# First layer norm in two parts: four token tiles ahead of the first attention, twelve inside it

### What does this kernel compute?

```python
def _layernorm(x, axis=-1, eps=1e-05):
    m = jnp.mean(x, axis=axis, keepdims=True)
    v = jnp.var(x, axis=axis, keepdims=True)
    return (x - m) / jnp.sqrt(v + eps)

x = x + _L0_xattn_ref(_layernorm(x), ctx_512, Wq, Wkv_expand, Wout)  # 16 heads of 16, causal, 32 queries x 32 keys
x = x + _L0_attn_ref(_layernorm(x), ...)    # 16 heads of 128, one shared key and value head
x = x + _L0_ffn_ref(_layernorm(x), ...)     # 16 blocks, 4 used by each token
x = x + _L1_xattn_ref(_layernorm(x), ...)   # latent attention over 257 keys
x = x + _L1_attn_ref(_layernorm(x), ...)    # grouped attention
x = x + _L1_ffn_ref(_layernorm(x), ...)     # 8 experts, the best one for each token
```

### Which lines change?

The order of the loads changes: first quarter of x, constants, query weight, key and value weight, context, then the other three quarters, then the output weight, which has a semaphore of its own (`got_ao`), waited for by TensorE ahead of the first output product. In the front block VectorE now takes the statistics of the first four tiles alone and makes their factors; ScalarE makes the three bf16 tables, and TensorE runs four of the products that nobody reads. In the first attention the roots over 16 tiles and six unread products at its start are gone. VectorE takes the statistics of tiles 4 to 7 at the end of pipeline step -1, and at the end of step 0 those of tiles 8 to 15 and the factors of tiles 4 to 15. The second caller of `small_attention` passes empty lists and is as before.

```diff
--- before.py
+++ after.py
@@ -194,7 +194,7 @@
         engine.wait_ge(semaphore, count)
 
 
-def small_attention(nc, name, scope, moments, x_sb, consts, ident, ident16, causal16, made, loaded, cross, w,
+def small_attention(nc, name, scope, moments, x_sb, consts, ident, ident16, causal16, made, loaded, out_loaded, rest, cross, w,
                     ctx32=None, beside=None, background=None):
 
 
@@ -239,7 +239,8 @@
     scores_made, scores_out, shifted_ready, exps_ready = (sem(n) for n in ("scores_made", "scores_out", "shifted_ready", "exps_ready"))
     probs_turned, probsT_ready = sem("probs_turned"), sem("probsT_ready")
     probs_ready, o_made, oT_ready, out_made, x_ready = (sem(n) for n in ("probs_ready", "o_made", "oT_ready", "out_made", "x_ready"))
-    dve_roots, dve_next, taken, dve_s1, dve_s2 = (sem(n) for n in ("dve_roots", "dve_next", "taken", "dve_s1", "dve_s2"))
+    dve_roots, dve_next, taken, rest_taken, dve_s1, dve_s2 = (
+        sem(n) for n in ("dve_roots", "dve_next", "taken", "rest_taken", "dve_s1", "dve_s2"))
 
     with nc.Block() as block:
 
@@ -252,8 +253,6 @@
                 for n in range(products):
                     nc.tensor.matmul(ps_o[:, :], ident, consts[:, 0:512], start=True, stop=True)
 
-            if cross:
-                keep_busy(6)
             for s, n in loaded:
                 pe.wait_ge(s, n)
 
@@ -326,6 +325,9 @@
                 last.then_inc(o_made, 1)
 
             def finish(t):
+                if isinstance(t, int) and t == 0:
+                    for s, n in out_loaded:
+                        pe.wait_ge(s, n)
                 pe.wait_ge(oT_ready, t + 1)
                 for c in range(KC):
                     if cross:
@@ -454,8 +456,6 @@
             s1, s2 = Link(dve, dve_s1, 1), Link(dve, dve_s2, 2)
             for s, n in made:
                 dve.wait_ge(s, n)
-            if cross:
-                moments.roots(dve, dve_roots, EPS_LN)
 
             def queries_out(t):
                 dve.wait_ge(qk_made, t + 1)
@@ -530,6 +530,15 @@
                     residual(i - 1)
                 if isinstance(i, int) and i == -1 and not cross:
                     moments.roots(dve, dve_roots, EPS_LN, 1.0, LAST, x_sb)
+                if isinstance(i, int) and i in (-1, 0):
+                    for got, tiles in rest[i + 1]:
+                        dve.wait_ge(got, 16)
+                        for t in tiles:
+                            last = moments.take(t, x_sb[:, t, :])
+                if isinstance(i, int) and i == 0 and rest[1]:
+                    last.then_inc(rest_taken, 1)
+                    dve.wait_ge(rest_taken, 1)
+                    moments.roots(dve, dve_roots, EPS_LN, 1.0, range(rest[0][0][1][0], TILES))
 
             run_steps(dve, step, -2, TILES, 2, TILES - 3)
 
@@ -1979,7 +1988,7 @@
         a_kv = sb1("a_kv", [P, 1, 2 * DIM])
         a_o = sb1("a_o", [P, KC, DIM])
         ctx32 = sb1("ctx32", [P, TILES, P])
-        got_a = sem("got_a")
+        got_a, got_ao = sem("got_a"), sem("got_ao")
         b_q = sb1("b_q", [P, KC, HEADS * DH])
         b_kv = sb1("b_kv", [P, KC, 2 * DH])
         b_o = sb1("b_o", [P, HEADS, DIM])
@@ -1990,7 +1999,9 @@
         def chunks(ap):
             return ap.rearrange("(c p) n -> p c n", p=P)
 
-        with nc.Block() as block:
+        first_taken, first_roots = sem("first_taken"), sem("first_roots")
+        with ExitStack() as first, nc.Block() as block:
+            unread = scope("first", first)[1]("unread")
 
             @block.sync
             def _(sp):
@@ -1999,14 +2010,13 @@
 
                 load_x(0)
                 sp.dma_start(consts[:, :], d["consts"]).then_inc(got_consts, 16)
-                load_x(x_part)
                 sp.dma_start(a_q[:, :, :], chunks(d["a_wq"])).then_inc(got_a, 16)
                 for half in (slice(0, CTX), slice(CTX, 2 * CTX)):
                     sp.dma_start(a_kv[half, 0, :], d["a_wkv"]).then_inc(got_a, 16)
                     sp.dma_start(ctx32[half, :, :], d["ctx32"].rearrange("c (t k) -> c t k", t=TILES)).then_inc(got_a, 16)
-                load_x(2 * x_part)
-                load_x(3 * x_part)
-                sp.dma_start(a_o[:, :, :], chunks(d["a_wo"])).then_inc(got_a, 16)
+                for n in range(x_part, TILES, x_part):
+                    load_x(n)
+                sp.dma_start(a_o[:, :, :], chunks(d["a_wo"])).then_inc(got_ao, 16)
 
             @block.gpsimd
             def _(pool):
@@ -2016,17 +2026,27 @@
             @block.vector
             def _(dve):
                 nc.vector.memset(zeros[:, :], 0.0).then_inc(zeros_made, 1)
-                for t in range(TILES):
-                    if t % x_part == 0:
-                        dve.wait_ge(got_x[t // x_part], 16)
-                    moments.take(t, x_sb[:, t, :])
-                    if t == x_part - 1:
-                        dve.wait_ge(got_consts, 16)
-                        nc.vector.tensor_copy(sel16[:, :], consts[0:16, C_SEL:C_SEL + 1024]).then_inc(made16, 1)
-                        nc.vector.tensor_copy(ident16[:, :], ident).then_inc(made16, 1)
-                        nc.vector.tensor_copy(causal16[:, :].rearrange("p (h k) -> p h k", h=HEADS // 2),
-                                              consts[:, C_CAUSAL:C_CAUSAL + SEQ].unsqueeze(1).to_broadcast([P, HEADS // 2, SEQ]))\
-                          .then_inc(made16, 1)
+                dve.wait_ge(got_x[0], 16)
+                for t in range(x_part):
+                    last = moments.take(t, x_sb[:, t, :])
+                last.then_inc(first_taken, 1)
+                dve.wait_ge(first_taken, 1)
+                dve.wait_ge(got_consts, 16)
+                moments.roots(dve, first_roots, EPS_LN, 1.0, range(x_part))
+
+            @block.scalar
+            def _(act):
+                act.wait_ge(got_consts, 16)
+                nc.scalar.copy(ident16[:, :], ident).then_inc(made16, 1)
+                nc.scalar.copy(causal16[:, :].rearrange("p (h k) -> p h k", h=HEADS // 2),
+                               consts[:, C_CAUSAL:C_CAUSAL + SEQ].unsqueeze(1).to_broadcast([P, HEADS // 2, SEQ])).then_inc(made16, 1)
+                nc.scalar.copy(sel16[:, :], consts[0:16, C_SEL:C_SEL + 1024]).then_inc(made16, 1)
+
+            @block.tensor
+            def _(pe):
+                pe.wait_ge(got_consts, 16)
+                for n in range(4):
+                    nc.tensor.matmul(unread[:, :], ident, consts[:, 0:512], start=True, stop=True)
 
         def load_bc(sp):
             sp.dma_start(b_g[:, :], d["b_g"]).then_inc(got_b, 16)
@@ -2051,7 +2071,9 @@
         phase = ExitStack()
         with phase:
             small_attention(nc, "xattn0", lambda n: scope(n, phase), moments, x_sb, consts, ident, ident16[:, :], causal16[:, :],
-                            [(got_consts, 16), (made16, 3)], [(got_a, 96)], True,
+                            [(got_consts, 16), (made16, 3)], [(got_a, 80)], [(got_ao, 16)],
+                            [[(got_x[1], range(x_part, 2 * x_part))],
+                             [(got_x[n], range(n * x_part, n * x_part + x_part)) for n in (2, 3)]], True,
                             {"q": a_q, "k": a_kv[:, :, 0:DIM], "v": a_kv[:, :, DIM:2 * DIM], "o": a_o}, ctx32, scale_b, load_bc)
 
         phase = ExitStack()
@@ -2128,7 +2150,7 @@
         phase = ExitStack()
         with phase:
             small_attention(nc, "attn1", lambda n: scope(n, phase), moments, x_sb, consts, ident, ident16[:, :], causal16[:, :],
-                            [], [(got_e, 7 * 16)], False, {"q": e_q, "k": e_k, "v": e_v, **e_bias}, background=load_ups_and_downs)
+                            [], [(got_e, 7 * 16)], [], [[], []], False, {"q": e_q, "k": e_k, "v": e_v, **e_bias}, background=load_ups_and_downs)
         release_semaphores()
 
         phase = ExitStack()
```

### Where does the old version spend its time?

One profiled execution on the slowest core, in us unless ns is written; L12 is line 12 of the kernel. 1 busy time (PEld: TensorE's weight loads), 2 busy tenths in 40 slices (PEclk: granted clock), 3 DMA queues, 4 the chain that ended last, 5 costly groups with the idle time before them and its releaser, 6 DMA issues. The chain is left out here.

```text
span 1318.1 us, 33017 instructions
## 1 busy us (share of the span) xinstructions
PE 1224.0 (93%) x12817; PEld 947.0 (72%) x12818; DVE 773.1 (59%) x1978; ACT 523.5 (40%) x1506; POOL 227.5 (17%) x297
## 2 busy tenths in 40 slices
PE   3999899999999689999979999999879998899997
PEld 1777688887888469887957777777558886646664
DVE  3788755544554455553257888888848998402221
ACT  0666454334443212211045555556515664112221
POOL 0500000000000000000145455555200000032222
PEclk9999999999999889999589999999988998699999
DMA  8200000000000057000001111111165000122221
GB/s 259 97 0 0 1 1 1 0 0 0 0 0 0 1 136 199 0 0 13 21 11 50 51 48 37 36 48 49 35 222 179 0 0 20 53 78 36 41 45 13
DMA packets 54224, 58.79 MB, mean 45 GB/s; under 512 B 12176, under 2 KB 46096, under 8 KB 53520
## 3 DMA queue, kind: packets, MB, share of 16 engines
q1 hardware_dynamic: 50080, 53.67, 14.4%
q0 software_dynamic: 4080, 4.22, 1.6%
HBM read 48.38 MB, written 10.41 MB: 45 GB/s over the span
## 5 line engine op out<-in xcount | busy, mean ns | idle before, releaser
L1481 ACT ACTIVATE xattn_exps<-xattn_ps_s,xattn_top 128x256 f32<-128x256 f32 x256 | 117.8, 474 | 77.3 <-DVE xattn_top L1546 77.3
L597 PEld LDWEIGHTS attn_ps_q<-attn_xnT,w_b_q 128*128 128x128 f32 x1024 | 118.8, 193 | 12.6 <-issue 12.6
L649 PE MATMUL attn_ps_out<-w_b_o,attn_oT 128*128 128x256 f32 x512 | 116.5, 387 | 9.0 <-ACT attn_oT L718 5.5
L597 PE MATMUL attn_ps_q<-attn_xnT,w_b_q 128*128 128x128 f32 x1024 | 123.4, 277 | 0.0
L649 PEld LDWEIGHTS attn_ps_out<-w_b_o,attn_oT 128*128 128x128 f32 x512 | 98.3, 195 | 24.0 <-issue 6.4
L1070 POOL TENSOR_TENSOR fold_last_cos<-raw_last,all_consts 64x64 f32<-64x64 f32 x1 | 0.3, 313 | 566.5 <-POOLq L882 566.5
L696 ACT COPY attn_qT<-attn_ps_q 128x512 f32<-128x512 f32 x64 | 38.0, 594 | 148.3 <-PE attn_ps_q L597 148.3
L1553 DVE STREAM_TRANSPOSE xattn_expsT<-xattn_exps 128x1024 f32<-128x1024 f32 x64 | 79.4, 1241 | 21.0 <-ACT xattn_exps L1481 21.0
L1543 DVE TENSOR_REDUCE xattn_raw_top<-xattn_ps_s 128x4 f32<-128x1024 f32 x64 | 77.8, 1215 | 15.9 <-PE xattn_ps_s L1392 15.7
L1417 PE MATMUL xattn_ps_o<-all_d_b,xattn_ctxT 128*128 128x256 f32 x256 | 63.4, 404 | 17.3 <-POOL xattn_ctxT L1321 17.1
L1392 PE MATMUL xattn_ps_s<-xattn_kT,xattn_qT 64*32 64x256 f32 x2048 | 69.9, 382 | 3.1 <-ACT xattn_exps L1481 3.1
(11 more groups left out here) (304 smaller groups left out, 2552.3 us busy)
## 6 DMA issues: line engine op xcount, KB each, us to landing
xattn_inverse<-xattn_inverse_rows SPq DMA_DIRECT2D x32, 256.0 KB, 4.1
all_c<-in_ctx SPq DMA_DIRECT2D x64, 64.0 KB, 1.9
moe_gate<-in_f_gate SPq DMA_DIRECT2D x8, 512.0 KB, 8.0
moe_up<-in_f_up SPq DMA_DIRECT2D x8, 512.0 KB, 7.9
moe_down<-in_f_down SPq DMA_DIRECT2D x8, 512.0 KB, 9.5
sorted_x<-all_zeros SPq DMA_DIRECT2D x1, 2944.0 KB, 14.1
experts_x_in<-sorted_x SPq DMA_DIRECT2D x23, 128.0 KB, 2.3
all_x<-in_x SPq DMA_DIRECT2D x4, 512.0 KB, 9.3
```

Source lines behind the costliest of these rows:

```text
L597: last = nc.tensor.matmul(ps_q[g % 2][:, h * P:(h + 1) * P], wq[:, c, head * DH:(head + 1) * DH], xnT[u][:, c, :], start=(c == 0), stop=(c ...
L649: last = nc.tensor.matmul(ps_out[:, 0:DIM], oT[:, h, :, :].rearrange("p b q -> p (b q)"), wo[:, h, :], start=(h == 0), stop=(h == HEADS - 1))
L1481: nc.scalar.activation(exps[g % 2][:, nkeys * k:nkeys * (k + 1)], ps_s[g % 2][:, nkeys * k:nkeys * (k + 1)], ACT.Exp, bias=top[u][:, n:n + ...
```

### How long did it take before?

| | us |
|---|---|
| median of 3 runs | 1324.23 (1317.57 to 1327.89) |
| the profiled execution | 1319.93, span 1318.1 |
| TensorE busy in the span | 1224.0 (93%) |
| VectorE busy in the span | 773.1 (59%) |
| ScalarE busy in the span | 523.5 (40%) |

### Faster or slower?

The kernel needs nearly the same time, 0.46% less.

| | median, us | runs |
|---|---|---|
| before, run beside the change | 1318.39 (1314.68 to 1327.92) | 16 |
| after | 1314.29 (1308.14 to 1321.32) | 16 |

The ratio is 0.9954, with a 95% interval of 0.9936 to 0.9971: 0.0046 x 1318.39 = 6.1 us faster (3.8 to 8.4). The profiled execution took 1314.38 us, span 1312.6 (before: 1318.1).

The account below looks back on a forecast made before the run. It took the first attention's start to shift all later stages, with VectorE pacing the pipeline there. Its terms, -13.7 for the start, +6 for late VectorE work and +0.7 for a colder TensorE, sum to -7: 1317 us, range 1309 to 1325.

Parts of the forecast that it names:

- The start: Front of the first attention: first tile turned at about 14.3 us, once the context lands, 13.7 us earlier than before.
- The unread products: Front block: TensorE's four products that nobody reads, at 0.6 to 1.2 us each, end near 12 to 13 us.
- The first four late tiles: First attention, before the first scores: VectorE's work on four tiles, 1.4 us, falls in its wait and is hidden.
- The late work behind the first tile's softmax: End of step 0: eight statistics and twelve roots on VectorE, together 6.6 us, about 6 of them paid in full.
- The slower TensorE: First attention: a colder TensorE after the change, added to the sum as 0.7 us.
- the gain reaches the end whole: Later stages: all start when the first attention ends, so its gain or loss should reach the end whole.
- The way to the other side: Late x and context: start about 20, 4 us wait in step 0, half clock, end 1328; slower by over 1%: 0.06.

### Why was the prediction right, and which of its terms were off?

The change made the kernel 6.1 us faster (ratio 0.9954, 0.9936 to 0.9971; 1318.39 to 1314.29 us by the medians), where 7 us were forecast. The main cause is an earlier start of the first attention that is a little over half paid back: the first tile is turned 12.92 us earlier, and 6.91 us of that are lost again inside the first attention, because the statistics and factors of the other twelve tiles now stand in VectorE's way. With that late work left out and constants in its place, the kernel gave nothing back (0.03 us up to the last exponential of the second stage) and ended 11.1 us ahead (ratio 0.9916, 0.9890 to 0.9943).

The forecast of 1317 us was counted from 1324.23, the median of three runs, while sixteen runs put the kernel before at 1318.39. So the change of 7 us is what can be judged, and not the time.

- The start, forecast 13.7 us earlier, came 12.92 earlier. Its reason held: the context's landing ends the front, not the factors (done at 10.37), not the casts that went to ScalarE (8.81), and not the four unread products (13.55). With 512 KB of x put back ahead of the context, the first tile was turned 1.03 us later, though it had been normalised at its old time (13.97 against 13.94). The term was too large by 0.8 us because the landing was put at about 14: the context's second half was issued 0.75 us earlier than before (4.16 instead of 4.91), but TensorE's wait for it ended at 15.04.
- The unread products were priced at 0.6 to 1.2 us each, to end near 12 to 13. That was misread: six of them took 7.47 us in the kernel before, 1.25 each on the mean, and the four took 6.27, 1.57 each. It did not change the sum, but they were closer to setting the start than forecast: the front block lasts until they are done, VectorE normalises the first tile behind it, and that tile was ready at 14.35, 0.7 us before the context.
- The first four late tiles (1.4 us) were to be hidden in VectorE's wait for the first scores. They were: it took them in 1.39 us, and that wait shrank from 3.08 to 1.78.
- The late work behind the first tile's softmax (statistics of eight tiles, factors of twelve) was put at 6.6 us, and took 6.60 (28.58 to 35.18). That about 6 of it would be paid was right where the second tile's scores are read (5.71 lost there), but not as the price of VectorE's work alone. With TensorE kept busy by four unread products through its 3.57 us wait, in one execution, as much was lost up to there (5.68) but 4.12 in all: TensorE was further ahead afterwards, and VectorE's waits for it shrank (from 0.81 to none at the first residual). That recovery was missing in the sum.
- The slower TensorE was put at 0.7 us, for which no row was given. This is the term that was mis-sized: it cost 6.91 - 4.12 = 2.79. The granted clock fell to 0.54 from 35.84 to 42 us, behind the wait; 1.20 us more were lost there, and the recovery did not come. The two errors, 4.1 for 6 and 2.8 for 0.7, nearly cancel (6.91 against 6.7). That the sum held is luck, not a right account of the two prices.
- That the gain reaches the end whole held as far as the runs can tell: 6.01 us at the end of the second stage, 6.1 (3.8 to 8.4) by the ratio.
- The way to the other side (x and context landing late, a start near 20, a wait of 4 us with TensorE falling to half clock) came true in its last part alone: TensorE waited 3.57 us and the granted clock fell to 0.54, but for VectorE's factors and not for a landing. The start was at 15.04, and VectorE's late statistics show no wait for x at 20.14 or 28.58.
- That the gain is mere removal of the six unread products at the start is excluded: the kernel before without them took 1.0010 times as long (0.9988 to 1.0032). Its first four passes behind an idle TensorE took 3.60 us instead, against 1.88 in the kernel before, where the six products stand ahead of them.

On the clock the trace agrees with the Trainium skill, "TensorE: Matmul & The Clock Gate", Part 1, in kind: it calls the throttled state the default, which activity releases. Here 0.54 was granted behind the wait of 3.57 us and 1.00 when the wait was filled.

### What carries over to other kernels?

Work that is moved out of a front into a running pipeline costs what it takes from the engine that paces the pipeline, so look for a step where that engine waits and put it there (the statistics of four tiles here, hidden in the wait for the first scores), not where it is busy (those of the other eight, and the factors of twelve). Count the wait that the move makes for TensorE as well: the slow clock behind one wait of 3.57 us cost 2.8 us, two fifths of what was given back, as the kernel with that wait filled by unread products shows up to the end of its second stage; what filling it is worth at the end was not measured beyond one execution. And find out which landing ends the front: once x had been cut to a quarter, the context set the start. With 512 KB of x put back ahead of it the first tile was turned 1.03 us later, and in that execution slower products and slower factors behind it had made this 3.9 us by the end of the second stage.

### What did the runs show of the hardware?

- Two TensorE waits were paid twice, by the wait itself and by the slower products behind it: one of 3.57 us for VectorE's factors (granted clock 0.54 from 35.84 to 42 us), and, with the second quarter of x put back ahead of the context, one of 2.48 us for the context (0.79 from 16.07 to 24). Behind the wait of 1.49 us for the context in the kernel after, the clock stayed at 1.00.
- The granted clock is not shown to explain the slow passes at the very start: the column reads 1.00 there, yet the eight passes of the four unread products took 0.78 us each on the mean, and the four passes behind them 0.47.
- The transfers moved 204 GB/s from 7.28 to 13.55 us, where by the order of issue the query weight and, over 64 partitions each, the halves of the key and value weight and of the context are under way, and 371 from 15.04 to 29.88, where loads over 128 partitions are, at the same full DMA share (1.03 and 1.07). The Trainium skill, "SBUF — State Buffer", section "Can I just issue two DMAs to hit both halves?", says that only a transfer over all 128 partitions reaches all 16 ports; the two rates agree with that, though no run here loaded the context in another shape.
- The same dependent small VectorE instructions over 12 tiles took 3.86 us in the kernel after (from 31.32) and 5.25 with the second quarter of x put back ahead of the context (from 33.95), where all of them ran beside GpSimd, which had begun its scaling of the next stage's weights at 33.31 and at 33.05; that GpSimd is the cause was not tested.
